# Scattering expert results per expert, one-pass quantisation in the last stage, and normalisation in halves

## What was changed

The fill of the expert buffer moves from the expert block to the key stage, which copies two filled arrays in device memory. Each buffer row gets a 257th number, the place of its token's pair; the index for an expert's scatter is read from its own rows. Results go straight to their pairs' rows, and four plain loads fetch them. The last stage clamps no more (the scaled values can't pass 127), adds MAGIC in the pass that scales, and takes it off in the copies behind the transposes. TensorE's loop over the tiles is written out. The normalisation does its statistics and its scaling by halves of the tokens, and its transposes by halves first.

```diff
 # key stage, head of the SyncE queue
+            sp.dma_start(g.xbuf[0:E * CAP, :], g.a["empty"]).then_inc(g.empty_out, 16)
+            sp.dma_start(g.ypairs[0:2 * T, :], g.a["zeros"]).then_inc(g.empty_out, 16)
 # normalisation, VectorE
+            for half in range(2):
+                for t in range(HT * half, HT * half + HT):
+                    dve.bn_stats(st[:, t, :], g.x[:, t, :]).then_inc(stats, 1)
...
+                dve.tensor_scalar(rs[:, tiles(half)], mv[:, tiles(half), 1], 1e-5, None, ALU.add).then_inc(std[half], 1)
+            for half in range(2):
+                dve.wait_ge(std[half], 2)
+                dve.reciprocal(rs[:, tiles(half)], rs[:, tiles(half)]).then_inc(std[half], 1)
...
 # normalisation, TensorE
-                k, half = n // 2, n % 2
+                k, half = n % 2, n // 2
 # experts, SyncE
-            sp.wait_ge(zeroed, 1)
-            for n in range(0, SLOTS, 1024):
-                sp.dma_start(xbuf[n:n + 1024, :]..., zero[:, :]).then_inc(zero_out, 16)
...
                     sp.wait_ge(xT_psum, e + 1)
+                    sp.wait_ge(pair_ready, e + 1)
                     sp.dma_start(xe[i][:, :], xbuf[bass.ds((e + 2) * CAP, CAP), :]).then_inc(x_in[i], 16)
+            for i in range(2):
+                sp.wait_ge(y_stored[i], 16 * (E // 2))
+            for n in range(2):
+                for k in range(2):
+                    sp.dma_start(yg[:, k, 4 * n:4 * n + 4, :], by_tile[:, k, 4 * n:4 * n + 4, :]).then_inc(gathered[n], 16)
 # experts, GpSimd
+            pool.tensor_copy(rows[:, :, :, D], pair_id[:, :, :]).then_inc(rows_ready, 1)
+            pool.tensor_tensor(rows[:, 1, :, 0:D], g.xn[:, :, :], ...ones..., ALU.mult).then_inc(rows_ready, 1)
...
-                        in_=g.xn[:, t, :], in_offset=None).then_inc(scattered, 16)
+                        in_=rows[:, k, t, :], in_offset=None).then_inc(scattered, 16)
+            for e in range(E):
+                pool.wait_ge(pair_ready, e + 1)
+                pool.wait_ge(y_ready, e + 1)
+                pool.indirect_dma_start(
+                    out=ypairs, out_offset=bass.IndirectOffsetOnAxis(ap=slot_pair[:, e:e + 1], axis=0),
+                    in_=ye[e % 2][:, :], in_offset=None).then_inc(y_stored[e % 2], 16)
-            for t in range(NT):
-                for k in range(2):
-                    pool.indirect_dma_start(out=yg[:, n, :], ..., in_=ybuf, ...gu[:, n:n + 1]...)
 # experts, ScalarE
+            act.activation(rows[:, 0, :, 0:D], g.xn[:, :, :], ACT.Copy).then_inc(rows_ready, 1)
...
-                    act.dma_start(ybuf[e * CAP:(e + 1) * CAP, :], ye[1 - i][:, :]).then_inc(y_stored[1 - i], 16)
 # experts, VectorE, first stage of an expert
+                    dve.wait_ge(x_in[i], 16 * pair + 16)
+                    dve.tensor_copy(slot_pair[:, n:n + 1], xe[i][:, D:D + 1]).then_inc(pair_ready, 1)
 # last stage, VectorE: tokens, now by halves
-                ins = dve.tensor_scalar(xq[:, t, :], g.xn[:, t, :], sx[:, t:t + 1], 127.0, ALU.mult, ALU.min)
-            dve.tensor_scalar(xq[:, :, :], xq[:, :, :], -128.0, MAGIC, ALU.max, ALU.add).then_inc(rounded, 1)
-            dve.tensor_scalar(xq[:, :, :], xq[:, :, :], MAGIC, None, ALU.subtract).then_inc(x_steps, 1)
+                    dve.tensor_scalar(xq[:, t, :], g.xn[:, t, :], sx[:, t:t + 1], MAGIC, ALU.mult, ALU.add).then_inc(x_quant, 1)
+            for n in range(0, 4, 2):
+                dve.wait_ge(xT_psum, n + 1)
+                dve.tensor_scalar(xqT[:, 0, ...], turned[n][:, 0:HALF], MAGIC, None, ALU.subtract).then_inc(xT_ready, 1)
 # last stage, VectorE: a tile
-                dve.tensor_scalar(h[:, :], h[:, :], m[:, 3:4], 127.0, ALU.mult, ALU.min).then_inc(h_sc, 1)
-                dve.tensor_scalar(h[:, :], h[:, :], -128.0, MAGIC, ALU.max, ALU.add).then_inc(h_sc, 1)
-                dve.tensor_scalar(h[:, :], h[:, :], MAGIC, None, ALU.subtract).then_inc(h_steps, 1)
+                dve.tensor_scalar(h[:, :], h[:, :], m[:, 3:4], MAGIC, ALU.mult, ALU.add).then_inc(h_steps, 1)
 # last stage, ScalarE
-                act.activation(hT[:, 0:4, :]..., pt[:, 0:4 * TT], ACT.Copy).then_inc(hT_ready, 1)
+                act.activation(hT[:, 0:4, :]..., pt[:, 0:4 * TT], ACT.Identity, bias=magic[:, 0:1]).then_inc(hT_ready, 1)
+            for n in range(1, 4, 2):
+                act.activation(xqT[:, 1, ...], turned[n][:, 0:HALF], ACT.Identity, bias=magic[:, 0:1]).then_inc(xT_act, 1)
 # last stage, TensorE
-            with pe.Fori(0, NT // 2 - 1) as u:
-                for i in range(2):
-                    tile(2 * u + i, i, False)
+            for t in range(NT - 1):
+                tile(t, t % 2, False)
```

More of the change, by code:

```diff
@@ L383, in phase_layernorm @@
         ps = [ctx.enter_context(nc.psum_tensor(f"{name}_ps{i}", [P, 512], F32)) for i in range(4)]
-        stats, std, xn_ready = g.sem(f"{name}_stats"), g.sem(f"{name}_std"), g.sem(f"{name}_xn_ready")
+        stats, xn_ready = g.sem(f"{name}_stats"), g.sem(f"{name}_xn_ready")
+        std = [g.sem(f"{name}_std{half}") for half in range(2)]
         tr, copied = g.sem(f"{name}_tr"), g.sem(f"{name}_copied")
@@ L396, in _ @@
                 split_wq(pool, g, 0)
+        HT = NT // 2
+        tiles = lambda half: slice(HT * half, HT * half + HT)
         @block.vector
         def _(dve):
-            for t in range(NT):
[L401 to L412, removed]
+            for half in range(2):
+                for t in range(HT * half, HT * half + HT):
+                    dve.bn_stats(st[:, t, :], g.x[:, t, :]).then_inc(stats, 1)
+                dve.wait_ge(stats, NT * half + HT)
+                for t in range(HT * half, HT * half + HT):
+                    dve.bn_aggr(mv[:, t, :], st[:, t, :]).then_inc(stats, 1)
+                dve.wait_ge(stats, NT * half + NT)
+                dve.tensor_scalar(rs[:, tiles(half)], mv[:, tiles(half), 1], 1e-5, None, ALU.add).then_inc(std[half], 1)
@@ L413, in _ @@
+            for half in range(2):
+                dve.wait_ge(std[half], 2)
+                dve.reciprocal(rs[:, tiles(half)], rs[:, tiles(half)]).then_inc(std[half], 1)
+                dve.wait_ge(std[half], 3)
+                for t in range(HT * half, HT * half + HT):
+                    dve.tensor_scalar(g.xn[:, t, :], g.x[:, t, :], mv[:, t, 0:1], rs[:, t:t + 1],
+                                      ALU.subtract, ALU.mult).then_inc(xn_ready, 1)
             for n in range(0, 4, 2):
                 dve.wait_ge(tr, n + 1)
-                dve.tensor_copy(g.xnT[:, n // 2, 0:HALF], ps[n][:, 0:HALF]).then_inc(copied, 1)
+                dve.tensor_copy(g.xnT[:, 0, n // 2 * HALF:(n // 2 + 1) * HALF], ps[n][:, 0:HALF]).then_inc(copied, 1)
@@ L417, in _ @@
         @block.scalar
         def _(act):
-            act.wait_ge(std, 1)
-            act.activation(rs[:, :], rs[:, :], ACT.Sqrt).then_inc(std, 1)
+            for half in range(2):
+                act.wait_ge(std[half], 1)
+                act.activation(rs[:, tiles(half)], rs[:, tiles(half)], ACT.Sqrt).then_inc(std[half], 1)
             for n in range(1, 4, 2):
                 act.wait_ge(tr, n + 1)
-                act.activation(g.xnT[:, n // 2, HALF:T], ps[n][:, 0:HALF], ACT.Copy).then_inc(copied, 1)
+                act.activation(g.xnT[:, 1, n // 2 * HALF:(n // 2 + 1) * HALF], ps[n][:, 0:HALF], ACT.Copy).then_inc(copied, 1)
@@ L427, in _ @@
             for n in range(4):
-                k, half = n // 2, n % 2
-                pe.wait_ge(xn_ready, 4 * half + 4)
-                for t in range(4):
+                k, half = n % 2, n // 2
+                pe.wait_ge(xn_ready, HT * (half + 1))
+                for t in range(HT):
                     mm = pe.transpose(ps[n][:, t * TT:(t + 1) * TT],
-                                      g.xn[:, 4 * half + t, k * P:(k + 1) * P], g.ident[0:TT, 0:TT])
+                                      g.xn[:, HT * half + t, k * P:(k + 1) * P], g.ident[0:TT, 0:TT])
                 mm.then_inc(tr, 1)
@@ L1865, in phase_moe @@
         mcol, ei, w, den = sb("mcol", [TT, NT]), sb("ei", [TT, 2, NT]), sb("w", [TT, 2, NT]), sb("den", [TT, NT])
-        ps_, valid, base, sidx, gidx = [sb(n, [TT, 2, NT]) for n in ("pcol", "valid", "base", "sidx", "gidx")]
-        su, gu = sb("su", [TT, 2 * NT], U32), sb("gu", [TT, 2 * NT], U32)
-        zero = sb("zero", [P, 2048])
+        ps_, valid, base, sidx = [sb(n, [TT, 2, NT]) for n in ("pcol", "valid", "base", "sidx")]
+        su, slot_pair = sb("su", [TT, 2 * NT], U32), sb("slot_pair", [P, E], U32)
+        rows = sb("rows", [TT, 2, NT, D + 1])
         FB = FF - P
@@ L1871, in phase_moe @@
         w2a, w2b = sb("w2a", [P, E + 1, D]), sb("w2b", [FB, E + 1, D])
-        xe, xeT, ye = [[sb(f"{n}{i}", [P, 2 * P]) for i in range(2)] for n in ("xe", "xeT", "ye")]
+        xe = [sb(f"xe{i}", [P, D + 1]) for i in range(2)]
+        xeT, ye = [[sb(f"{n}{i}", [P, 2 * P]) for i in range(2)] for n in ("xeT", "ye")]
```

(119 more changed lines are left out.)

36 lines of the change are left out of this document (10 added, 26 removed).

## The computation

```python
x = x + _L0_xattn_ref(_layernorm(x), ctx_1024, ...)
x = x + _L0_ffn_ref(_layernorm(x), ...)      # 16 experts, 2 per token, capacity 128
x = x + _L1_xattn_ref(_layernorm(x), ctx_1024, ...)
x = x + _L1_ffn_ref(_layernorm(x), ...)      # ternary weights, 8-bit activations

# _L0_ffn_ref, its routed part
buf = jnp.zeros((E, CAP, D)).at[e, posc].add(x_pairs)      # a token's row to each of its 2 experts
h = silu(einsum('ecd,eid->eci', buf, W1)) * einsum('ecd,eid->eci', buf, W3)
out = jnp.einsum('eci,edi->ecd', h, W2)
y_pairs = out[e, posc] * (w.reshape(-1) * valid)[:, None]
y = y_pairs.reshape(T, K, D).sum(axis=1)

# _L1_ffn_ref
def act_quant(x):
    scale = 127.0 / jnp.clip(jnp.max(jnp.abs(x), axis=-1, keepdims=True), EPS, None)
    return jnp.clip(jnp.round(x * scale), -128.0, 127.0) / scale
gate = silu(bitlinear(x, w_gate)); up = bitlinear(x, w_up)
return bitlinear(gate * up, w_down)          # bitlinear quantises its input with act_quant
```

## Where the time went without the edit

| what | value |
|---|---|
| median of 3 runs | 2377.38 us (2376.2 to 2377.73) |
| the profiled execution | 2380.05 us, span 2378.2 us |
| TensorE busy | 2121.2 us (89%) |
| VectorE busy | 1753.7 us (74%) |
| ScalarE busy | 1183.9 us (50%) |
| GpSimd busy | 1240.3 us (52%) |
| mean granted TensorE clock | 0.935 |

### Its profile

The page is one execution under the profiler, slowest core; times in us unless marked ns, Lnnn a source line. Parts: engine busy times, 40 slices in busy tenths (PEclk is TensorE's granted clock), DMA queues, the critical chain, the costliest instruction groups (busy, mean ns, idle before and its releaser), DMA issues. The chain is left out here.

```text
span 2378.2 us, 46452 instructions
## 1 busy us (share of the span) xinstructions
PE 2121.2 (89%) x16728; PEld 1697.7 (71%) x16728; DVE 1753.7 (74%) x2341; ACT 1183.9 (50%) x2067; POOL 1240.3 (52%) x993
## 2 busy tenths in 40 slices
PE   4899999999999479999998792978999999999865
PEld 2688788788788357777777541656999999998633
DVE  5788887888888556666674434769999999998367
ACT  1688888888888225565554121542333333333202
POOL 1566666666665133344331113306999999997100
PEclk8999999999999669999999776989999999999977
DMA  2324324324322313334330432342222222220400
GB/s 86 90 93 157 121 92 157 121 94 155 121 106 119 138 67 130 114 121 146 129 112 30 184 93 71 112 135 95 84 80 85 84 102 75 88 93 22 182 0 16
DMA packets 97713, 243.79 MB, mean 103 GB/s; under 512 B 31313, under 2 KB 69106, under 8 KB 88290
## 3 DMA queue, kind: packets, MB, share of 16 engines
q1 hardware_dynamic: 91442, 228.87, 27.3%
q10 hardware_dynamic: 4608, 9.44, 1.0%
q0 software_dynamic: 1536, 3.67, 0.5%
HBM read 142.87 MB, written 99.09 MB: 102 GB/s over the span
## 5 line engine op out<-in xcount | busy, mean ns | idle before, releaser
L347 DVE TENSOR_REDUCE rk<-n_sq 128x1024 f32 (+2 forms) x384 | 465.8, 1213 | 123.1 <-ACT n_sq L295 120.7
L295 ACT ACTIVATE n_sq<-n_slot 128x1024 f32<-128x1024 f32 (+1 forms) x384 | 394.7, 1028 | 142.7 <-PE n_slot L255 133.2
L253 PE MATMUL n_slot<-n_wh,n_yh 128*128 128x512 f32 (+1 forms) x768 | 318.1, 414 | 9.4 <-PEq L444 9.4
L1704 DVE TENSOR_REDUCE a_mpart<-a_pre 112x2 f32<-112x1024 f32 (+1 forms) x192 | 218.8, 1184 | 118.7 <-PE a_pre L1542 118.7
L255 PE MATMUL n_slot<-n_wh,n_yl 128*128 128x512 f32 (+1 forms) x768 | 302.9, 394 | 0.0
L254 PE MATMUL n_slot<-n_wl,n_yh 128*128 128x512 f32 (+1 forms) x768 | 302.3, 394 | 0.0
L1640 ACT ACTIVATE a_pr<-a_sc 128x448 f32<-128x448 f32 (+1 forms) x384 | 205.4, 545 | 191.1 <-PE a_sc L1571 178.7
L1348 POOL TENSOR_TENSOR p_S<-p_S,a_mb 128x896 f32<-128x896 f32 x94 | 256.4, 2763 | 20.8 <-ACT a_mb L1387 20.8
L227 POOL TENSOR_TENSOR n_khat<-n_kb,n_rs 128x240 f32<-128x240 f32 x192 | 114.6, 597 | 234.3 <-DVE n_rs L362 234.3
L1348 POOL TENSOR_TENSOR a_S<-a_S,a_mb 128x896 f32<-128x896 f32 x84 | 228.8, 2760 | 3.6 <-ACT a_mb L1387 3.6
L1400 ACT ACTIVATE p_S<-p_S 128x896 f32<-128x896 f32 x96 | 91.6, 954 | 171.2 <-POOL p_S L1348 166.8
(11 more groups left out here) (363 smaller groups left out, 4713.2 us busy)
## 6 DMA issues: line engine op xcount, KB each, us to landing
vdram<-n_v SPq DMA_DIRECT2D x16, 1632.0 KB, 5.3
a_v<-vdram SPq DMA_DIRECT2D x16, 1632.0 KB, 6.8
kTdram<-n_kT SPq DMA_DIRECT2D x16, 1484.0 KB, 5.0
a_kT<-kTdram SPq DMA_DIRECT2D x16, 1484.0 KB, 7.2
n_yT<-in_ctxT SPq DMA_DIRECT2D x16, 750.0 KB, 8.8
yhdram<-n_yh SPq DMA_DIRECT2D x16, 750.0 KB, 6.4
yldram<-n_yl SPq DMA_DIRECT2D x16, 750.0 KB, 8.5
a_yh<-yhdram SPq DMA_DIRECT2D x16, 750.0 KB, 4.4
```

Of the source, the lines that this page charges most:

```text
L253: pe.matmul(dst, high, wh[:, cols], start=True, stop=False)
L295: act.activation(sq[0:n, w, :], slot[w][0:n, :], ACT.Square).then_inc(slot_free, 1)
L347: dve.tensor_reduce(g.rk[0:n, b, j, 8 * s:8 * s + 8], sq[0:n, (2 * j + s) % 3, :].rearrange("p (h d) -> p h d", h=8), X, ALU.add)\
L1704: dve.tensor_reduce(mpart[:, chunk, k:k + 2], pre[group % 2][0:QP, :, 0:hi - lo], X, ALU.max).then_inc(pre_max, 1)
```

## Measured

The kernel now needs 1.0% less time.

The changed kernel takes 2353.76 us (median of 4 runs, 2352.34 to 2354.13) against 2377.39 us before; the ratio is 0.9898, 95% interval 0.9886 to 0.991. The profiled execution's span is 2352.3 us, 25.9 us shorter.

A forecast was written before the change was run, and what follows sets the result against it. The prediction took chains of waits, in which no engine has other work, to bound the changed places. It summed 10.8 + 4.7 + 8 + 2 - 0.5 = 25.0 us gained, so 2352 us, range 2344 to 2363.

The forecast's parts named there:

- The expert stage's end: Behind the last expert: one scatter, plain loads and sums take 15.2 us instead of 26.0, a gain of 10.8 us.
- The fill of the two buffers at the head of the key stage: Key stage's queue: slower only if the 3 MB hold back each first batch, at 30 us: 2382 us; slower: 0.02.
- The front of the last stage: First reduction to first matmul: passes go, copies are shared, transposes overlap; 12.4 us become 7.7, a gain of 4.7.
- The tiles: Last stage's eight tiles: two passes leave VectorE's chain, 10.1 us at most; TensorE limits some tiles, so 8 us.
- The normalisations: First half's tokens are turned while the second is scaled: 0.5 us gained each, 2 us in all.
- The index copy per expert: Expert stage: the extra copy on VectorE falls into its wait for the transposes; 0.5 us put against it.

## Afterwards

### Why the prediction was right

The change saved 23.6 us (2377.39 to 2353.76 us, ratio 0.9898), where 25 us and 2352 us had been forecast. The main causes are two. The larger: sixteen gathers that GpSimd issued one by one, and the sums that waited for them, went from the end of the expert stage: with the old expert block put back alone the kernel took 2366.85 us. The smaller: two passes per tile went from VectorE's chain in the last stage: with them put back alone it took 2361.07 us.

**The expert stage's end: forecast 10.8 us, measured 10.4** in the profile taken first (from the last expert's result to the next normalisation). From the routing's first copy to that normalisation the kernel before took 126.02 us and the changed one 115.61 us, but 117.08 us in its second profile, so 8.9 to 10.4 us. The forecast summed the scatter (1 us more than the store it replaces), the first two plain loads (5 us) and all sums (9.2 us) to 15.2 us from the landing of a plain store. The scatter cost 0.62 us more: from the start of ScalarE's last copy to the first load are 3.60 us, and to the first gather before 2.98 us. The scatter itself is no slower than the store (2.46 us from its start to the first load, against 2.56 us from the store's to the first gather), but GpSimd starts it 1.14 us after that copy's start, where ScalarE started its store after 0.42 us. The loads were put too low: 5.63 us to the first sum, and 5.6 to 6.8 us over the six profiles with the new block. The sums took 9.31 us.

One wait the forecast did not have. Two buffers hold the experts' results, and where the pipeline drains, ScalarE stood idle for 1.81 us, until the scatter from two experts earlier had landed, before it could copy the last result; before the change it stood idle there for 0.90 us, behind TensorE. Against the kernel before this cost nothing: TensorE's last expert product now starts 0.95 us earlier after the routing's first copy, and the wait takes that back, so that the last copy starts 95.30 us after it, against 95.31 us.

**The fill of the two buffers at the head of the key stage: forecast free, and free.** The one way to a slower kernel that the forecast named was that the fill would hold that stage back by 30 us. The stage took 1309.91 us with the fill and 1310.79 us with it taken out. (The forecast had the fill at 3 MB; the two transfers are of 2056 and 1792 KB, so 3.8 MB.)

**The front of the last stage: forecast 4.7 us, measured 4.85** (12.39 to 7.54 us from the first reduction to the first gate product). Two passes over all tokens left, two of four copies went to ScalarE, and the transposes start 3.08 us after the first reduction.

**The tiles: forecast 8 us of at most 10.1, measured 7.68 in the profiles and 7.3 in time with the passes put back alone.** The mechanism is as forecast: where VectorE never waits, the sums of two tiles into x are 5.04 us apart, and 6.30 us with the two passes back. In the other tiles VectorE waits for a tanh that ScalarE computes from TensorE's products, and these waits, from the second tile on, came to 5.48 us in the changed kernel's first profile against 3.64 us before. Such a tile takes 5.7 to 6.0 us where its gate product (the first of its matmuls) runs at the high clock and 7.4 to 7.6 us where it runs at the low one (two profiles of the changed kernel). At the low clock it had taken 6.8 to 8.2 us before the change and takes 7.0 to 7.2 us with the passes put back alone (6.2 us at the last gate product), so there the passes bring little.

The forecast had TensorE as the limit in some tiles but did not ask for the clock, and that its 8 came so near is in part luck. From the first gate product to the last sum the changed kernel's tiles took 54.20 and 55.79 us in two profiles, with three and four gate products at the low clock; the same code took 57.21 us with five in the kernel with the old normalisations. Before the change it was 62.31 us with five. At the same count of five the gain is 4.8 to 5.1 us (the 4.8 against 57.48 us with TensorE's loop put back, as it was before); the rest of the 8.1 us between 62.31 and 54.20 went with fewer products at the low clock, and the 7.3 us hold such a part too, since the kernel with the passes back had six. Whether taking the passes out lowers that count was not shown. With TensorE's waits filled by products that nobody reads, six of eight gate products were fast and the tiles took 51.82 us, though the kernel's time fell by only 2.0 us, which the intervals do not separate from nothing.

A small part was given back on ScalarE. Taking off the constant there needs a bias, and the three copies of a tile take 0.63, 0.44 and 0.34 us instead of 0.55, 0.35 and 0.25; TensorE's wait for them grew from 1.08 to 1.35 us in the fast tiles. The Trainium skill, page "ScalarE: Activation LUTs", section "What ACT_TABLE_LOAD costs", says that each [128,1] pointer operand adds about 93 ns to an activation; the trace agrees, with 0.08 to 0.09 us more in each of the three copies, whose function changed from Copy to Identity along with the bias.

**The normalisations: forecast 0.5 us each, measured 0.58, 0.59, 0.10 and 0.58** against the kernel with the old normalisations. The first one's did not last: the first query operation behind it still started at 28.05 us, against 27.83 us before, since it waited for TensorE. The third one's was lost beside GpSimd's work. So some 1.3 of the 2 us forecast reached the time.

**The index copy per expert: forecast 0.5 us lost, measured none to speak of.** From the last sum of the shared part to the last expert's gated product are 45.58 us, against 45.49.

Two readings stay open. TensorE's loop written out or not differed by some 3 us in time, and the old normalisations cost 4 to 5 us instead of the 1.9 us that their stretches show; in both, the difference lies in tiles whose code was the same or nearly so, with five slow gate products against three or four. All eight runs of these two kernels (2355.25 to 2359.41 us) lie above all eight of the changed kernel (2351.24 to 2355.05 us), which speaks for a cost of the edits, though the 95% intervals overlap; whether they shift the pattern of the clock or the runs merely fell so was not settled. And the 1.28 us gained in the second attention lie in untouched code, which took 800.8 to 804.4 us over the eight profiles.

### What to carry to other kernels

A row of small indirect transfers behind the last result is paid issue by issue (1.24 us each here); if the index can travel with the data, each producer can scatter as it ends, and plain loads fetch the sum's inputs. When passes leave one engine's chain, work out the other engine's chain for the same tile first, at both levels of its clock, because the gain ends where that chain begins. And when results leave through fewer buffers than the store takes steps, look at the drain of the pipeline: a wait can appear there that the steady state hid (here 1.81 us).

### What the runs showed of the hardware

The eight tiles of the last stage vary by some 3 us between kernels whose code there is the same (54.20 to 57.21 us), along with TensorE's clock, which goes back and forth there between 1.2 and 2.4 GHz: gate products of 1.6 and 0.91 us stand side by side in one profile, and the profile of 54.20 us has three slow ones, that of 57.21 us five. The first two gate products were slow in all eight profiles; in the stretch ahead of them, from the first reduction to the first gate product of the changed kernel, TensorE was busy for 3.30 of 7.54 us and the granted clock was 0.50.

A VectorE operation on four columns can take ten times its usual time beside GpSimd. From the timeline of the changed kernel, third normalisation:

```profile
1459.92 0.17 DVE L414 TENSOR_SCALAR l_rs<-l_mv 112x4 f32<-112x4 f32 x1
...
1461.70 1.89 POOL L774 TENSOR_TENSOR q_wqh<-q_wq,ones 128x1024 fp32r<-128x1024 f32 x1 [21.84 <-DMA q_wq<-in_L_Wq]
1461.84 1.77 DVE L414 TENSOR_SCALAR l_rs<-l_mv 112x4 f32<-112x4 f32 x1
...
1463.67 2.34 POOL L776 TENSOR_TENSOR q_wql<-q_wq,q_wqh 128x1024 fp32r<-128x1024 f32 x1
1463.73 3.39 DVE L420 TENSOR_SCALAR l_xn<-x,l_mv,l_rs 112x256 f32<-112x256 f32 x4
```

The same instruction takes 0.17 us alone and 1.77 us when it starts just behind GpSimd's, and it ends with GpSimd's to 0.02 us; the four scalings behind it take 3.39 us instead of 1.38. The Trainium skill, page "GPSIMD Engine Reference", section "Key points", says that GpSimd shares its SBUF interfaces with VectorE and contends with VectorE instructions that run in a 2-port mode or have two inputs in SBUF. The trace agrees that the two contend, with these two rows; in which mode the instruction ran it does not show. So a saving on VectorE that only moves its work under GpSimd's is lost, as most of the third normalisation's was: of 0.58 us, the gain of the others, 0.10 us was left.
